# Products of probabilities and values in two bursts of 512 columns a batch instead of four of 256

**Trace summary.** The page is one execution under the profiler, slowest core; times in us unless marked ns, Lnnn a source line. Parts: engine busy times, 40 slices in busy tenths (PEclk is TensorE's granted clock), DMA queues, the critical chain, the costliest instruction groups (busy, mean ns, idle before and its releaser), DMA issues.

```text
span 504.3 us, 10206 instructions
## 1 busy us (share of the span) xinstructions
PE 444.1 (88%) x3597; PEld 317.0 (63%) x3597; DVE 375.2 (74%) x696; ACT 287.0 (57%) x443; POOL 231.9 (46%) x408
## 2 busy tenths in 40 slices
PE   1558889996748999999999999999999999989785
PEld 0358888874535666666767667666676766656454
DVE  6999999938626687787877878777787877867243
ACT  1297888851014566565665656566575665565541
POOL 6015555526621655647457374664647556322011
PEclk9859999998987999999999999999999999999999
DMA  7980000004413042331414223142231413310011
GB/s 214 227 163 2 0 0 0 0 1 59 60 41 64 18 100 57 91 62 63 99 42 103 45 82 83 41 103 62 84 64 60 101 45 103 62 61 22 24 42 43
DMA packets 33499, 32.70 MB, mean 65 GB/s; under 512 B 4720, under 2 KB 30768, under 8 KB 33200
## 3 DMA queue, kind: packets, MB, share of 16 engines
q1 hardware_dynamic: 32976, 31.94, 26.7%
q10 hardware_dynamic: 480, 0.20, 0.4%
HBM read 5.87 MB, written 8.39 MB: 28 GB/s over the span
## 4 chain that ended last, share of the span: by engine, by line
PE 65%; DVE 19%; issue 6%; ACT 4%; DMA 3%; DVEq 1%; POOL 1%; SPq 1%; ACTq 1%; POOLq 0%
PE max_ps L458 12%; PE rest_ps L489 12%; PE exp_ps L472 11%; PE rest_ps L510 7%; PE rest_ps L542 6%; DVE region L1130 5%; DVE region L1122 4%; PE rest_ps L440 3%; PE rest_ps L551 3%; DVE neg_max L1171 3%; PE rest_ps L556 3%; PE rest_ps L533 2%; DMA k_stack<-arena 2%; PE rest_ps L516 2%; PE rest_ps L505 1%
## 5 line engine op out<-in xcount | busy, mean ns | idle before, releaser
L1171 DVE TENSOR_REDUCE neg_max<-max_ps 128x4 f32<-128x1024 f32 x124 | 150.9, 1217 | 49.2 <-PE max_ps L458 49.1
L759 ACT ACTIVATE arena<-exp_ps 128x1024 f32<-128x1024 f32 x128 | 131.3, 1026 | 91.3 <-PE exp_ps L472 91.2
L458 PE MATMUL max_ps<-k_stack,region 96*128 96x256 bf16 x496 | 77.0, 278 | 10.7 <-DMA k_stack<-arena 5.4
L472 PE MATMUL exp_ps<-region,k_stack 99*128 99x256 bf16 x512 | 78.2, 275 | 1.9 <-DMA region<-max_t 1.3
L489 PE MATMUL rest_ps<-arena,tokens 128*17 128x256 f32 x1024 | 67.8, 382 | 2.3 <-ACT arena L759 2.3
L458 PEld LDWEIGHTS max_ps<-k_stack,region 96*128 96x128 bf16 x496 | 43.2, 98 | 40.1 <-DVE neg_max L1171 22.7
L864 POOL TENSOR_TENSOR region<-region 128x448 f32<-128x448 f32 x32 | 35.8, 1141 | 53.6 <-DVE region L1122 53.6
L472 PEld LDWEIGHTS exp_ps<-region,k_stack 99*128 99x128 bf16 x512 | 48.3, 98 | 18.1 <-DMA region<-max_t 4.1
L931 POOL TENSOR_TENSOR arena<-arena 128x512 bf16<-128x512 f32 x15 | 17.3, 1154 | 72.4 <-ACT arena L787 72.4
L510 PE MATMUL rest_ps<-wqkv_sb,h_feat 128*128 128x392 f32 x128 | 47.8, 502 | 0.0
L489 PEld LDWEIGHTS rest_ps<-arena,tokens 128*17 128x17 f32 x1024 | 23.5, 97 | 28.8 <-issue 14.9
(11 more groups left out here) (177 smaller groups left out, 754.3 us busy)
## 6 DMA issues: line engine op xcount, KB each, us to landing
region<-arena SPq DMA_DIRECT2D x96, 128.0 KB, 3.4
x_keep<-arena SPq DMA_DIRECT2D x16, 256.0 KB, 2.3
out<-h_all SPq DMA_DIRECT2D x16, 256.0 KB, 2.1
k_stack<-arena SPq DMA_DIRECT2D x90, 32.0 KB, 3.0
h_all<-in_xh SPq DMA_DIRECT2D x1, 2048.0 KB, 12.2
h_all<-in_xh SPq DMA_DIRECT2D x2, 1024.0 KB, 18.8
arena<-region SPq DMA_DIRECT2D x2, 512.0 KB, 8.7
arena<-h_feat SPq DMA_DIRECT2D x1, 448.0 KB, 5.9
```

The costliest lines, as they stand in the source:

```text
L458: last = pe.matmul(dst[:, i, SEQ * t:SEQ * (t + 1)], q_stack[b % STACKS][0:STACK, n, P * t:P * (t + 1)], k_stack[b % STACKS][0:STACK, j, : ...
L472: last = pe.matmul(exp_ps[:, i, SEQ * t:SEQ * (t + 1)], k_stack[b % STACKS][0:KROWS, j, P * t:P * (t + 1)], q_stack[b % STACKS][0:KROWS, n ...
L759: act.activation(probs[g % 2][:, 2 * half:2 * half + 2, :], exp_ps[:], ACT.Exp, scale=SCALE) \
L1171: dve.tensor_reduce(neg_max[b % 2][:, :, :, g, c].rearrange("p t i -> p i t"), src[:].rearrange("p i (t k) -> p i t k", t=TT), AX.X, ALU.m ...
```

**Old kernel.**

| what | value |
|---|---|
| time, median of 3 runs (lowest, highest) | 507.37 us (507.13, 510.44) |
| profiled execution, its own time | 506.31 us |
| span of the profile | 504.3 us |
| TensorE matmul busy | 444.1 us (88%) |
| VectorE busy | 375.2 us (74%) |
| ScalarE busy | 287.0 us (57%) |
| GpSimd busy | 231.9 us (46%) |
| chain that ended last: TensorE, VectorE, ScalarE | 65%, 19%, 4% |
| one step (the burst of `values` at 300.10 us to the same one at 321.59 us) | 21.49 us |
| busy between 300.00 and 321.50 us: TensorE, VectorE, ScalarE, GpSimd | 21.43, 16.87, 13.20, 12.12 us |
| granted TensorE clock in that stretch | 1.00 |

**Task.**

```python
q = (hidden_states @ Wq.T + bq).reshape(b, t, H, HD)          # H = 16, HD = 16
k = (hidden_states @ Wk.T + bk).reshape(b, t, HKV, HD)        # HKV = 4
v = (hidden_states @ Wv.T + bv).reshape(b, t, HKV, HD)
q = q * cos + rotate_half(q) * sin
k = k * cos + rotate_half(k) * sin
k = jnp.repeat(k, G, axis=2)                                  # G = 4 query heads share one
v = jnp.repeat(v, G, axis=2)
scores = jnp.einsum('bthd,bshd->btsh', q, k) * scale
probs = jax.nn.softmax(scores, axis=2)
context = jnp.einsum('btsh,bshd->bthd', probs, v).reshape(b, t, DIM)
return context @ Wo.T + bo
```

**Patch.** A unit of scores still has two heads, but the order of the units is another: units 0 to 3 are the groups `g` = 0 and 1 for key heads 0 and 1, then for key heads 2 and 3, and units 4 to 7 the same for `g` = 2 and 3. Two units fill one block of probabilities, in which the two groups lie side by side, so that one instruction of `values` multiplies 512 columns. `values` runs twice a batch, each after four units, and there are three blocks of probabilities instead of two buffers. In the list of TensorE the four calls become two; the first one stands after `exp_scores(s, 4)`, the second in the next step where `values(post, 3)` stood. `exp_scores(s, 6)` moves ahead of `down`. On VectorE `row_max(near, 7)` moves ahead of `square`.

```diff
+def unit_heads(u):
+    return 2 * (u // 4) + u % 2, (u // 2) % 2
...
-        probs = [arena[:, 2048 * i:2048 * (i + 1)].rearrange("p (j f) -> p j f", j=NKV) for i in range(2)]
+        probs = [m.rearrange("p (i t e q) -> p i t e q", i=2, t=TT, e=2)
+                 for m in (arena[:, 0:2048], arena[:, 2048:4096], region[:, 6144:8192])]
...
             def heads_of(u):
-                return [(score_column(j, u // 2), j, i) for i, j in enumerate((2 * (u % 2), 2 * (u % 2) + 1))]
+                g, c = unit_heads(u)
+                return [(score_column(j, g), j, i) for i, j in enumerate((2 * c, 2 * c + 1))]
...
-            def values(b, g):
+            def values(b, half):
...
-                pe.wait_ge(exp_done, UNITS * b + 2 * g + 2)
-                if g == 2:
+                pe.wait_ge(exp_done, UNITS * b + 4 * half + 4)
+                if half:
                     pe.wait_ge(ctx_out[0], b + 1)
-                elif g == 0:
+                else:
                     after(pe, ctx_out[1], b)
                 for t in range(TT):
                     for j in range(NKV):
-                        last = pe.matmul(ctx_ps[COL * j:COL * j + VW, SEQ * (g % 2):SEQ * (g % 2 + 1)],
-                                         tokens[:, b % TOKENS, t, QK_HEADS + j, :],
-                                         probs[g % 2][:, j, SEQ * t:SEQ * (t + 1)],
+                        block = probs[(4 * b + 2 * half + j // 2) % 3]
+                        last = pe.matmul(ctx_ps[COL * j:COL * j + VW, :], tokens[:, b % TOKENS, t, QK_HEADS + j, :],
+                                         block[:, j % 2, t].rearrange("p e q -> p (e q)"),
                                          start=(t == 0), stop=(t == TT - 1))
...
-                values(post, 3)
+                values(post, 1)
...
                 max_scores(near, 4)
-                values(s, 0)
                 idle(s, 5)
                 fill("wo0", post)
                 max_scores(near, 5)
...
                 exp_scores(s, 4)
-                values(s, 1)
+                values(s, 0)
                 idle(s, 5)
                 fill("up", post)
                 max_scores(near, 7)
                 exp_scores(s, 5)
                 fill("qkv0", pre)
+                exp_scores(s, 6)
                 idle(s, 7)
                 fill("down", post)
-                exp_scores(s, 6)
-                values(s, 2)
                 fill("mt", near)
...
 # ScalarE, exponentials(b, u)
-                g, half = u // 2, u % 2
-                if half == 0:
-                    after(act, pv_mm, 4 * b + g - 1)
-                act.activation(probs[g % 2][:, 2 * half:2 * half + 2, :], exp_ps[:], ACT.Exp, scale=SCALE) \
-                    .then_inc(exp_done, 1)
+                half, c, e = u // 4, (u // 2) % 2, u % 2
+                block = 4 * b + 2 * half + c
+                if e == 0 and block >= 3:
+                    act.wait_ge(pv_mm, (block - 3) // 2 + 1)
+                act.activation(probs[block % 3][:, :, :, e, :], exp_ps[:].rearrange("p i (t q) -> p i t q", t=TT), ACT.Exp,
+                               scale=SCALE).then_inc(exp_done, 1)
...
 # VectorE, step
                 statistics(pre, 0, ("t1",), st1, ag1)
+                row_max(near, 7)
                 square(post)
                 if s == CH:
                     choose(CH - 1, CH)
-                row_max(near, 7)
                 take("qkv0", pre)
                 take("down", post)
```

More of the change, by code:

```diff
@@ L764, in take_ctx @@
                     return
-                act.wait_ge(pv_mm, 4 * b + 2 * half + 2)
+                act.wait_ge(pv_mm, 2 * b + half + 1)
                 after(act, filled["t4b"], b)
@@ L1165, in row_max @@
                     return
-                g, c = u // 2, u % 2
+                g, c = unit_heads(u)
                 if u == 0:
@@ L1203, in take @@
                     dve.wait_ge(rs1, b + 1)
-                    after(dve, pv_mm, 4 * (b - TOKENS + 1))
+                    after(dve, pv_mm, 2 * (b - TOKENS + 1))
                     after(dve, roped, 2 * (b - TOKENS + 1))
```

**Effect.** New time over old: 1.0101, so slower.

The changed kernel takes 512.51 us (median of four runs, 510.99 to 513.62) against 507.25 us, a ratio of 1.0101 with an interval of 1.0074 to 1.0128: slower, by about 1%. The profiled execution took 512.35 us, its span is 510.6 us against 504.3 us.

What follows compares the result with a forecast made beforehand. TensorE was taken as the bound, VectorE close behind in one stretch. +0.08 us a step, 1.3 us over 16 steps, and 0.85 us in the tail gave about 509.5 us, 8 in 10 between 503 and 515 us.

Steps and rivals of the forecast that it cites:

- The cost of a burst: Burst of products on TensorE: 512 columns should take about 1.72 + 0.13 = 1.85 us, at 0.84 ns a column.
- The 0.1 us that I had put on leaving: Behind each burst on TensorE: a cost of about 0.1 us on leaving, beside 0.10 us on entry.
- The stretch between the fourth and fifth units of maxima: Burst there goes away, but the fourth's reduction holds the fifth unit until about 308.01 us: only 0.47 of over 1.1 us won.
- The sum of a step: One step of the loop: 1.70 us added less 1.62 us saved, +0.08 us a step.
- the two grown bursts: The two bursts that stay in a step grow by about 0.85 us each.
- the burst ahead of the transposed maxima: This burst goes whole, saving about 1.15 us a step.
- no gap worth naming: Steady part of the loop: TensorE is busy for nearly all of a 21.49 us step.
- the 0.6 us that I forecast: TensorE time in each step: two bursts instead of four save about 0.6 us.
- The ends of the loop: The step's 0.08 us carried over 16 steps makes 1.3 us, with 0.85 us more in the tail.
- the last burst: In the tail the last burst is exposed and costs 0.85 us more.

**Why the prediction was right in its middle and short at the ends.**

**The outcome and its main cause.** The kernel went from 507.25 to 512.51 us, 1.0% slower; I had forecast 509.5 us with 503 to 515 us as the range, and had given 0.60 to a change within 1% and 0.23 to more than 1% slower. The ratio of 1.0101 (1.0074 to 1.0128) lies just past that border. Two bursts do cost TensorE less than four. But the two that stayed grew from 0.99 to 1.84 us at places where TensorE itself was the limit, 1.70 us a step, and the two that went saved less than they had cost: the one between two units of maxima saved 0.47 us of more than 1.1 us, because TensorE has to wait there for VectorE's reduction, and at the two ends of the loop still less was saved. For the step this was shown by cutting each reduction to half its keys: then a step with two bursts takes 20.60 us and with four 20.79 us, where with the full reductions it is 21.63 against 21.49 us. The same cut took the loss of the first step, from the fourth unit of maxima to the first transposes of the contexts in the second step, from 1.72 to 0.62 us.

**The cost of a burst: right.** I put 512 columns at 1.85 us, from 0.84 ns a column and a fixed 0.13 us; it measured 1.84 us. Two bursts of 256 columns back to back took 1.85 us, so the saving lies in entering and leaving the column groups half as often, not in wider instructions. Entering shows as about 0.10 us ahead of each burst. The 0.1 us that I had put on leaving is not shown to be the burst's: scores behind a burst follow each other after 0.45 us, where 0.44 us is usual, and `wo0`, which took 0.99 us behind a burst, took 0.99 us also where it came behind a unit of maxima and the scores of the fourth exponentials followed it. The Trainium skill ("TensorEngine Tiling (Array Packing)", Key Properties) says that a change of the tiling mode drains the engine; the 0.10 us ahead of a burst agrees with it.

**The stretch between the fourth and fifth units of maxima: right, and the heart of it.** I said that the reduction, not the removed burst, would set the start of the fifth unit, and that 0.47 us of more than 1.1 us would be won there. It came out so: 2.05 us between the two units where it had been 2.52 us, with the fifth starting 0.05 us behind the end of the reduction. When a group of scores was put into the open wait, it cost nothing there and the step fell from 21.63 to 21.36 us. The Trainium skill ("TensorEngine Tiling (Array Packing)", PSUM Bottleneck) warns that copies out of PSUM may become the limit once tiling has made TensorE faster; this case agrees in kind, with a reduction in place of a copy, 1.21 us for a tile of two banks between one unit of maxima and the next.

**The sum of a step: right in kind, a little low.** I forecast 0.08 us more a step and 0.14 us was measured. By places it is 1.70 us for the two grown bursts, less 0.47 us between the two units of maxima, less 0.98 us for the burst ahead of the transposed maxima, less 0.12 us of an older wait for a reduction that went away: 0.13 us. I had put the third of these at 1.15 us, and it came out lower as `down`, now behind scores, takes 0.96 us instead of 0.86 us; the fourth I had not listed. I had also said that TensorE had no gap worth naming, and it had 0.66 us of waits in a step. Added up, they are in the kernel before 0.12, 0.17, 0.23 and 0.14 us; in the changed one 0.17, 0.23, 0.14, 0.16, 0.57 and 0.09 us, 1.36 us in all. So TensorE's own time fell from 20.83 to 20.27 us, 0.56 us, near the 0.6 us that I forecast, and 0.70 us of waits came in its place. Two of the new ones I had not listed: 0.16 us of `wo0` for VectorE to free its PSUM bank, and 0.09 us in `down`, ahead of the transposed maxima, for which the trace names no other engine.

**The ends of the loop: the step that failed.** I carried the step's 0.08 us over 16 steps and added 0.85 us for the last burst, which did grow so, from 0.99 to 1.85 us. But the profiles differ by 6.3 us, and only 1.7 us of that lies in the 12 steps of the middle: 0.4 us lie ahead of the first shortened place, where the clock was lower, 1.7 us were lost from there to the second step, and 2.5 us in the last ones, which I had taken for steps like the others. That the time lies within the range is owed in part to the range's width.

The steps 13 and 14 begin no new batch, so `qkv0` falls out between the scores of the sixth and of the seventh exponentials. In both kernels the seventh's come 1.72 us behind the sixth's, since ScalarE reads the tile in between. In the kernel before, `down`, a product of the feed-forward part, ran in that time. The change also moved the scores of the seventh exponentials ahead of `down`; TensorE now waits there 1.11 us for ScalarE, and `down` costs 0.96 us behind the wait. So the burst removed behind it saves 0.12 us in such a step, where it saves 0.98 us in the middle, and in step 13 both grown bursts are paid in full. This is read from the two traces. With the first of the grown bursts moved into that wait, the last three intervals became 2.4 us shorter in all. That move was no gain, 518.5 us, since at its place the burst had covered a wait for ScalarE's copy of the transposed hidden state, and without it each step of the middle took 22.10 us.

In the first step the removed burst won nothing: from the fourth to the fifth unit of maxima it is 2.38 us in both kernels. In the kernel before, TensorE was busy without a gap from 154.54 us up to the rise of its clock at about 158.5 us; the changed kernel stands idle for 1.3 us at that place, with a granted clock of 0.50, which is 1.2 GHz, up to 163 us. Up to the first burst that both kernels have, 1.0 of the 1.7 us is lost. Idle transposes at that place won about 0.8 us of the 1.7 us back.

**What stays open.** No run put `down` back into its wait alone, so its share of the last steps stands on the traces. With half of the reductions the last three intervals are still 1.5 us longer with two bursts; the trace has the same wait of 1.1 us with `down` behind it there. Why the clock fell earlier ahead of the first step in one profile than in the other is not known.

**What to carry to other kernels.**

Before merging work of the busiest engine, look at what each removed piece stands between: if two instructions there are linked through another engine, only the difference to that round trip is won, here 0.47 of more than 1.1 us. Where a change also reorders the list, ask which wait each moved piece had filled, as `down` did here. Put down the waits of each place before and after, and the first and last steps of a software pipeline by themselves, since with fewer stages running another engine may be the limit there. Where a merged piece opens a wait, other ready work in that place is free, as the scores moved ahead of the fifth unit were.

**What the runs showed of the hardware.**

Instructions of 512 and of 256 columns of float32 cost the same a column in the four column groups: 1.84 us for 16 instructions of 512 columns, 1.85 us for 32 of 256 without leaving the groups, and 2 x 0.99 us when they are left in between, with 0.10 us on each entry beside. A stretch of waits of about 1.3 us in the first step went with a granted clock of 0.50 over 158 to 163 us, against 0.93 with a burst of 1 us in its place and 0.74 with idle transposes. Profiles of the same code ahead of the loop differed by up to 2.6 us there (first scores of the exponentials at 144.32 and 146.89 us), so stretches are compared from a common mark.
